# Every fourth layer-normalised tile made on GpSimd instead of VectorE

**Profiler page.** The page is one execution under the profiler, slowest core; times in us unless marked ns, Lnnn a source line. Parts: engine busy times, 40 slices in busy tenths (PEclk is TensorE's granted clock), DMA queues, the critical chain, the costliest instruction groups (busy, mean ns, idle before and its releaser), DMA issues. The chain is left out here.

```text
span 6246.4 us, 68961 instructions; the slowest of 8 cores (6213.4 to 6246.4 us)
## 1 busy us (share of the span) xinstructions
PE 5365.8 (86%) x25607; PEld 2449.6 (39%) x25976; DVE 1262.8 (20%) x1821; ACT 1213.7 (19%) x2199; POOL 140.4 (2%) x269
## 2 busy tenths in 40 slices
PE   4672999899999999999999999999998599999554
PEld 1110444444444444444444444444444244444110
DVE  2666011111111111111111111111111000000275
ACT  3011222222222222222222222222221001101300
POOL 1000000000000000000000000000000100000100
PEclk9765999999999999999999999999999799999875
DMA  7030211211111111111111111111210523322305
GB/s 116 1 108 4 48 30 32 40 29 32 30 34 39 29 29 33 34 38 31 28 34 34 34 34 28 34 32 30 40 28 11 169 70 80 77 73 70 116 1 215
DMA packets 156911, 308.95 MB, mean 49 GB/s; under 512 B 90528, under 2 KB 107040, under 8 KB 140080
## 3 DMA queue, kind: packets, MB, share of 16 engines
q0 software_dynamic: 37808, 203.77, 16.4%
q1 hardware_dynamic: 118784, 100.75, 5.0%
HBM read 357.11 MB, written 83.89 MB: 71 GB/s over the span
## 5 line engine op out<-in xcount | busy, mean ns | idle before, releaser
L682 PE MATMUL PJ<-XB,W 128*128 128x512 bf16 x12001 | 2638.3, 379 | 125.4 <-DMA W<-wqkv 100.5
L682 PEld LDWEIGHTS PJ<-XB,W 128*128 128x128 bf16 x12288 | 1195.0, 98 | 1551.2 <-issue 124.4
L889 PE MATMUL APp<-XB,wos 128*128 128x512 bf16 x4014 | 881.2, 379 | 70.4 <-DMA wos<-wo 66.1
L777 DVE CAST otu<-OTP 128x256 bf16<-128x256 f32 x256 | 108.7, 425 | 3417.3 <-PE OTP L656 3417.3
L752 ACT ACTIVATE expT<-SC 128x512 bf16<-128x512 f32 x1152 | 591.1, 612 | 299.0 <-PE SC L625 277.8
L889 PEld LDWEIGHTS APp<-XB,wos 128*128 128x128 bf16 x4096 | 401.1, 98 | 550.4 <-issue 68.4
L625 PE MATMUL SC<-Qb,Kb 128*128 128x256 bf16 x2304 | 499.3, 320 | 76.9 <-ACT expT L752 43.9
L783 DVE RECIPROCAL rrt<-OTP 1x256 f32<-1x256 f32 x256 | 446.9, 1746 | 70.0 <-DVE otu L777 70.0
L650 PE MATMUL OTP<-expT,Vtok 128*128 128x256 bf16 x2304 | 312.5, 283 | 92.4 <-DMA Vtok<-Vb 92.3
L625 PEld LDWEIGHTS SC<-Qb,Kb 128*128 128x128 bf16 x2304 | 207.5, 108 | 343.7 <-issue 311.3
L656 PE MATMUL OTP<-expT,cstbb 128*1 128x256 bf16 x2304 | 308.9, 281 | 0.0
(11 more groups left out here) (164 smaller groups left out, 1953.6 us busy)
## 6 DMA issues: line engine op xcount, KB each, us to landing
W<-wqkv POOLq DMA_DIRECT2D x96, 1024.0 KB, 8.5
wos<-wo POOLq DMA_DIRECT2D x32, 1024.0 KB, 8.5
out<-z4fout SPq DMA_DIRECT2D x64, 512.0 KB, 3.2
XB<-xT POOLq DMA_DIRECT2D x32, 512.0 KB, 54.2
xspill<-XB SPq DMA_DIRECT2D x32, 512.0 KB, 9.8
otspill<-OTh SPq DMA_DIRECT2D x32, 512.0 KB, 2.8
XB<-otspill POOLq DMA_DIRECT2D x32, 512.0 KB, 22.3
x1r<-xspill POOLq DMA_DIRECT2D x32, 512.0 KB, 8.4
```

Source lines behind the costliest of these rows:

```text
L682: ins = t.matmul(PJ[k12 % 2], W[p % 3][:, dt * 128:(dt + 1) * 128], XB[:, dt * T + c * 512: dt * T + c * 512 + 512], start=(dt == 0), stop ...
L777: ins = v.tensor_copy(otu[iq % 2], OTP[iq % 2][:, 0:QC])
L889: ins = t.matmul(APs[k % 2], slot[ot % 2][:, dt * 128:(dt + 1) * 128], XB[:, dt * T + c * 512: dt * T + c * 512 + 512], start=(dt == 0), s ...
```

**Starting point.**

| | us |
|---|---|
| time, median of 2 runs (6644.48 to 6685.03) | 6664.75 |
| the profiled execution: its own time | 6248.02 |
| its span, slowest core (all cores 6213.4 to 6246.4) | 6246.4 |
| PE busy | 5365.8 (86%) |
| VectorE (DVE) busy | 1262.8 (20%) |
| GpSimd (POOL) busy | 140.4 (2%) |
| tile loop of z0, z4: first and last add starts | 173.5 to 261.7; 5933.0 to 6022.1 |

**Computes.**

```python
def _L0_ffn_ref(x, router_w, A, B):
    flat = x.reshape(-1, D)
    logits = flat @ router_w.T                      # 4 experts
    topk_vals, topk_idx = jax.lax.top_k(logits, 2)
    ...
    gates = jax.nn.softmax(sparse, axis=-1)
    mid = jnp.einsum('tf,erf->ter', flat, A)        # rank 16 each
    all_deltas = jnp.einsum('ter,eor->teo', mid, B) * LORA_SCALE
    delta = jnp.einsum('te,teo->to', gates, all_deltas)
    return delta.reshape(*x.shape[:-1], -1)

# x: (8, 2048, 4096)
x = x + 0.5 * _L0_ffn_ref(_layernorm(x, axis=-1), router_w, A, B)
x = x + _L0_attn_ref(_layernorm(x, axis=-1), Wq, bq, Wk, bk, Wv, bv, Wo, bo)
x = x + 0.5 * _L0_ffn_ref(_layernorm(x, axis=-1), router_w, A, B)
```

**Modification.** In both feed-forward stages, tiles 3, 7, ..., 31 (8 of 32) are multiplied and added on GpSimd, with a temporary of its own (`tmp2`) and a semaphore of its own (`lng`). TensorE takes the tiles in the same order as before. The normalisation ahead of attention is left as it was.

```diff
+    "lng" and "gch" are added to the names of the semaphores
     @blk.vector
         v.wait_ge(c_bcc.sem, bcc_tgt)
         for dt in range(NDT):
+            if dt % 4 == 3:
+                continue
             gate(v, dt)
             _chain(v, C["vch"], v.tensor_tensor(
                 tmp, XB[:, dt * T:(dt + 1) * T], sb, ALU.mult))
...
+    tmp2 = bufs["tmp2"]
+
+    @blk.gpsimd
+    def _(g):
+        g.wait_ge(c_bcc.sem, bcc_tgt)
+        for dt in range(NDT):
+            if dt % 4 != 3:
+                continue
+            gate(g, dt)
+            _chain(g, C["gch"], g.tensor_tensor(
+                tmp2, XB[:, dt * T:(dt + 1) * T], sb, ALU.mult))
+            if dt >= 2:
+                g.wait_ge(C["mlp"].sem, z["mlp"] + dt - 1)
+            ins = g.tensor_tensor(ln2[dt % 2], tmp2, mb, ALU.add)
+            _chain(g, C["gch"], ins)
+            C["lng"].inc(g.nop())
+
     @blk.tensor
         for dt in range(NDT):
-            t.wait_ge(C["ln"].sem, z["ln"] + dt + 1)
+            if dt % 4 == 3:
+                t.wait_ge(C["lng"].sem, z["lng"] + dt // 4 + 1)
+            else:
+                t.wait_ge(C["ln"].sem,
+                          z["ln"] + dt + 1 - (dt + 1) // 4)
...
     b["tmp"] = st.enter_context(nc.sbuf_tensor(f"{tag}tmpb", [128, T], BF16))[:]
+    b["tmp2"] = st.enter_context(nc.sbuf_tensor(f"{tag}tmp2b", [128, T], BF16))[:]
```

More of the change, by code:

```diff
@@ L223, in emit_ffn @@
     cstb = bufs["cstb"]
-    names = ["ln", "mlp", "mde", "lgt", "gA", "ge", "gB", "gt", "gte", "g",
-             "mtg", "d", "dev", "vch"]
+    names = ["ln", "lng", "mlp", "mde", "lgt", "gA", "ge", "gB", "gt", "gte",
+             "g", "mtg", "d", "dev", "vch", "gch"]
     C = {nm: _getc(ctrs, gst, nc, pfx + nm) for nm in names}
```

**Outcome.** The kernel now needs 1.2% more time.

| | before | after |
|---|---|---|
| median of all runs, us | 6469.27 (10 runs, 6237.6 to 6957.11) | 6852.75 (11 runs, 6317.81 to 7133.73) |
| ratio of the undisturbed runs | 1 | 1.012 (95% interval 1.0102 to 1.0137) |
| span of the profiled execution, us | 6246.4 | 6327.2 |
| DVE busy, us | 1262.8 | 1316.5 |
| POOL busy, us | 140.4 | 279.9 |

The kernel is 1.2% slower, about 75 us of the 6248.02 us of the profiled execution before. The medians can't be set against each other, because in many executions of either kernel the cores of one die run at a lower granted clock and the whole takes up to 13% longer (in the run that is the median after, cores 4 to 7 took 6833.4 to 6851.2 us at clock 0.83, and cores 0 to 3 took 6301.4 to 6319.0 us at 0.91 to 0.92); the ratio leaves those out.

The account below looks back on a forecast made before the run. VectorE was taken to set the tile loop's pace, with TensorE the next limit. Most of the serial case's 80 us, 65 us, was added to the time measured before, giving 6730 us, range 6655 to 6815.

Parts of the forecast that it names:

- What could be won: Feed-forward tile loops: TensorE is the next limit behind VectorE, so at most 0.26 us per tile, 17 us in all.
- The price of an operation: GpSimd's elementwise work on 2048 elements in the feed-forward loops: estimated 4 us, between 2.44 and 14 us.
- The serial case: Feed-forward tile loops: GpSimd and VectorE can't read SBUF at once; 16.4 us for four tiles, 80 us more over 16 groups.
- The other case: Two-buffer tile loop: GpSimd's 4 us, its matmuls 2.6, two more tiles' matmuls 5.2; 11.8 us for four tiles against 11.4.
- The absolute time: Whole kernel: 6730 us predicted, 65 us of it expected from the change in the feed-forward loops.

**Why the prediction was right and wrong.**

The main cause of the 1.2% is that GpSimd's operations, which read SBUF, and VectorE's operations with two SBUF inputs hold each other up in the two tile loops. VectorE had a quarter fewer operations and was busy 104.6 us instead of 78.4 in each loop, its multiplies 2460 ns in the mean instead of 1226; in most of its waits for matmuls, 10 us a loop more than before, GpSimd was computing as well. Sixteen such operations put on GpSimd beside the otherwise untouched kernel, with nobody waiting for them, lengthened each loop by 57 us; 32 memsets of together 57.7 us in their place left the time at 0.9993.

- **What could be won.** The prediction held that TensorE's 2.6 us a tile stands right behind VectorE's 2.86, so that at best 17 us could go. Right: with GpSimd's operations replaced by memsets that read nothing, and a third buffer for them, the loop came to 87.5 us against 94.5, 14 us for both stages, at TensorE's limit.
- **The price of an operation.** It was put at 4 us, between far bounds of 2.44 and 14 us. It is 4.05 us, undisturbed, for the multiply and the add alike. The Trainium skill, GPSIMD Engine Reference, Engine selection, puts such two-input work at about half VectorE's speed; here it is 4.05 us against 1.23, 3.3 times, and the measurement decides.
- **Operations in line.** The serial case, 16.4 us for four tiles instead of 11.4, was to add 80 us, of which 65 were forecast. The loops grew by 37.5 us each, 75 in all, or 4.7 us for four tiles. Right in mechanism and size, though only 26 of the 37.5 us show as longer VectorE operations and 10 as its waits beneath GpSimd's adds. The Trainium skill, SBUF — State Buffer, Who interferes with whom, says that VectorE with two SBUF inputs contends with a GpSimd instruction that reads SBUF and not with one that only writes. The trace agrees on both halves: 2124 ns beside GpSimd's multiplies, 1225 ns beside its memsets.
- **The chain without blocking.** The other case, GpSimd in turn between two buffers, was put at 11.8 us for four tiles, next to nothing more than before. That term was undersized. With GpSimd's operations replaced by memsets of about the same length the four tiles took 13.6 us and the loop 114.4 us, 20 us more than before. The sum had TensorE at 2.6 us for the tile that it waited for; on the core read, the granted clock after the wait was 0.50, the 1.2 GHz level, and the tile took 4.04 us. It didn't spoil the forecast of the change, since the serial case is longer still: in the changed kernel this cost hides behind the blocking, and a third buffer for GpSimd alone won nothing (132.5 against 132.1 us).
- **The absolute time.** This is the step that failed: the term of the sum that was mis-sized is its base. 6730 us was 65 us and the 6665 us measured before, the median of two runs, 417 us above the profiled execution of the same kernel, 6248.02. The sum took it that the median after would stand as far above its own. It stood 524 us above: 6852.75 against 6328.71. And the base didn't hold for the kernel before either, whose ten runs have a median of 6469.27, 221 us above. The runs of one kernel lay anywhere from 6237.6 to 6957.11 us before and from 6317.81 to 7133.73 after; the range of 6655 to 6815 allowed for the change and hardly for this, and the distance of 417 us was a warning. Where a median falls in such a spread is luck, and it would have been luck had it fallen inside the range. The difference that the change makes was sized well, 65 us against 75; the level to which it was added was not known to 2%.

**What to carry to other kernels.**

Before elementwise work goes from VectorE to GpSimd, look at what both engines' operations read: if both read SBUF, and VectorE's have two SBUF inputs, count their times as a sum. No run here tells what happens where VectorE's operations have one SBUF input. The sign of it in a trace is a VectorE group whose mean length grows though its shape didn't change, with ends shortly behind the ends of GpSimd's. And a slow helper in a short ring of buffers can cost, besides its own time, that of a consumer whose clock is lower after the gap (4.04 us a tile here instead of 2.6), so the helper needs a buffer of its own; but removing one limit shows nothing while another still holds the loop.

**What the runs showed of the hardware.**

- GpSimd operations that read SBUF and VectorE operations with two SBUF inputs block each other, both ways and all but completely. GpSimd's multiply took 4.04 to 4.05 us undisturbed and 4.77 us where a VectorE operation was under way, VectorE's 4.79 us instead of 1.23 behind a GpSimd operation. A blocked operation of VectorE still needs 1.07 to 1.08 us after GpSimd's end, of the 1.23 that it takes alone.
- Of GpSimd's operations on 128x2048 bfloat16, the memset takes 1.80 us and leaves VectorE at 1.225 us; multiply and add take 4.05 us.
- TensorE ran at a lower clock behind a wait for a slow helper. With GpSimd's operations replaced by memsets, TensorE waited 1.96 us for it in each of six rounds of the first loop. On core 1 the first matmul behind each of these waits took 0.60 to 0.61 us instead of 0.40; behind the one looked at closely the granted clock was 0.50, the 1.2 GHz level, after 3 us in which TensorE was busy 1.10 us at clock 0.99. On core 4 the first matmul behind each wait still took 0.38 us, and of the tile looked at closely the third to the eighth took 0.58 to 0.64 us. The tile behind the wait lasted 4.04 us on the one core and 4.03 us on the other.
